# The last expert layer: dense pieces moved around the routing, placed rows loaded by five transfers, and products without readers on TensorE

**Profiler page.** One profiled execution on the slowest core, in us unless ns is written; L12 is line 12 of the kernel. 1 busy time (PEld: TensorE's weight loads), 2 busy tenths in 40 slices (PEclk: granted clock), 3 DMA queues, 4 the chain that ended last, 5 costly groups with the idle time before them and its releaser, 6 DMA issues. The chain is left out here.

```text
span 1198.5 us, 26072 instructions
## 1 busy us (share of the span) xinstructions
PE 974.3 (81%) x9518; PEld 625.7 (52%) x9518; DVE 887.1 (74%) x2003; ACT 789.0 (66%) x1503; POOL 566.8 (47%) x508
## 2 busy tenths in 40 slices
PE   2688888745999965698999889989989889579875
PEld 1355555522444432265666666666656657435464
DVE  7689899656666677598888898888888987454530
ACT  2266776867555553599898998989898988350031
POOL 4100000021778843376677776767677773120415
PEclk9799999956999986799999999999999999765588
DMA  7410120040000001011111111111111110230140
GB/s 260 70 15 15 16 27 0 2 151 1 27 20 23 17 1 23 10 27 24 28 29 29 28 21 21 25 19 29 28 28 29 21 26 11 106 137 1 55 130 24
DMA packets 76175, 46.52 MB, mean 39 GB/s; under 512 B 55096, under 2 KB 72999, under 8 KB 75246
## 3 DMA queue, kind: packets, MB, share of 16 engines
q1 hardware_dynamic: 74632, 42.32, 14.8%
q0 software_dynamic: 1440, 2.82, 0.7%
HBM read 26.44 MB, written 8.77 MB: 29 GB/s over the span
## 5 line engine op out<-in xcount | busy, mean ns | idle before, releaser
L1526 POOL TENSOR_TENSOR e_p_lo<-e_probs,e_p_hi 128x1024 f16<-128x1024 f32 x64 | 136.4, 2131 | 120.0 <-ACT e_probs L1819 120.0
L1885 DVE TENSOR_REDUCE e_neg_max<-e_row_scores 128x1 f32<-128x512 f32 x256 | 166.9, 681 | 7.1 <-PE e_row_scores L1598 6.3
L1817 ACT ACTIVATE e_p_hi<-e_scores 128x512 f16<-128x512 f32 x256 | 152.6, 596 | 10.3 <-PE e_scores L1702 7.0
L1509 POOL TENSOR_TENSOR e_raw<-e_raw,e_inv 128x512 f32<-128x512 f32 x90 | 93.2, 1042 | 73.9 <-DVE e_inv L1857 73.9
L1614 PE MATMUL e_mix<-e_v_cols,e_p_hi 128*128 128x65 f16 x1024 | 107.8, 193 | 21.0 <-POOL e_p_lo L1526 20.3
L1701 PE MATMUL e_scores<-e_q_stack,e_k_stack 128*128 128x256 f16 x512 | 124.1, 274 | 0.2 <-DMA e_q_high<-e_neg_rows 0.2
L1702 PE MATMUL e_scores<-e_q_high,e_k_high 128*128 128x256 f16 x512 | 123.7, 273 | 0.0
L1614 PEld LDWEIGHTS e_mix<-e_v_cols,e_p_hi 128*128 128x128 f16 x1024 | 95.0, 96 | 34.5 <-POOL e_p_lo L1526 31.3
L1598 PE MATMUL e_row_scores<-e_k_high,e_q_high 65*128 65x512 f16 x256 | 97.8, 389 | 16.6 <-DVE e_neg_max L1885 14.7
L1615 PE MATMUL e_mix<-e_v_cols,e_p_hi 128*128 128x64 f16 x1024 | 107.8, 195 | 0.0
L1616 PE MATMUL e_mix<-e_v_cols,e_p_lo 128*128 128x65 f16 x1024 | 107.2, 192 | 0.0
(11 more groups left out here) (392 smaller groups left out, 2865.0 us busy)
## 6 DMA issues: line engine op xcount, KB each, us to landing
e_k_high<-e_k_stack SPq DMA_DIRECT2D x64, 128.0 KB, 2.6
e_q_high<-e_q_stack SPq DMA_DIRECT2D x32, 128.0 KB, 2.6
w<-in_w SPq DMA_DIRECT2D x2, 2048.0 KB, 10.7
c_w<-in_w SPq DMA_DIRECT2D x17, 192.0 KB, 2.4
placed_scratch<-in_no_rows SPq DMA_DIRECT2D x1, 2313.0 KB, 19.0
a_mask_q<-in_mask_q SPq DMA_DIRECT2D x4, 512.0 KB, 7.7
a_mask_k<-in_mask_k SPq DMA_DIRECT2D x1, 2048.0 KB, 13.9
parts_scratch<-a_parts SPq DMA_DIRECT2D x8, 256.0 KB, 3.2
```

The lines of the kernel that those rows point to most:

```text
L1509: nc.gpsimd.tensor_tensor(raw[par][:, j], raw[par][:, j], bc(inv[:, HU * j:HU * j + HU], (P, HU, D1), 2), ALU.mult).then_inc(normed, 1)
L1526: nc.gpsimd.tensor_tensor(p_lo[buf][i][:], probs[i][:], p_hi[buf][i][:], ALU.subtract).then_inc(lo_done[i], 1)
L1817: act.activation(p_hi[p % 2][i][:, at, :], scores[n % SBANKS][:], ACT.Exp).then_inc(exp_done, 1)
L1885: dve.tensor_reduce(neg_max[buf][:, 2 * i + qt:2 * i + qt + 1], row_scores[qt % RBANKS][:], AX.X, ALU.max, negate=True).then_inc(max_done, 1)
```

**Timings so far.**

| | us |
|---|---|
| time, median of 3 (lowest, highest) | 1199.35 (1197.91, 1200.99) |
| the profiled execution's own time | 1200.32 |
| its span in the trace | 1198.5 |
| rank loop, first product to last comparison | 1065.99 to 1131.03 |
| last indirect transfer of the placed rows issued | 1138.49 |
| first product of the placed experts | 1152.07 |

**Task.**

```python
capacity = int(math.ceil(T / E * 1.25))            # 320 for T = 2048, E = 8
probs = jax.nn.softmax(tokens @ router_w.T, axis=-1)
top1_idx, top1_prob = jnp.argmax(probs, axis=-1), jnp.max(probs, axis=-1)
order = jnp.lexsort((-top1_prob, top1_idx))
...
keep_sorted = pos_in_group < capacity
final_e = jnp.where(keep, top1_idx, 0)
for e in range(E):
    h = jax.nn.relu(tokens @ W1[e] + b1[e])        # 128 -> 512
    y = h @ W2[e] + b2[e]                          # 512 -> 128
    out = out + jnp.where((final_e == e)[:, None], y, 0.0)
```

**Change tried.** Three more dense pieces (7 instead of 4) run before the turns of the routing's tables. `spin` issues products of 512 columns into a hidden bank that nothing reads: 6 before the turns, 5 behind them, and in the loop 1 or 2 behind each step that has no dense piece. A dense piece stands behind every third step instead of every second, and 12 of them instead of 8 are left for after the loop. The placed rows are loaded by five transfers with a semaphore each. VectorE takes the answers of chunk 1 behind the loop instead of in it.

```diff
+        arrived = [(placed_in, 0), (keep["wo0_in"], 16)] + [
+            (keep["loaded"][i], 16 * STACK_DMAS * len(range(i, B, RING))) for i in range(RING)]
...
+        FIRST, LEFT = FB + 3, 12
...
-            sp.dma_start(placed[:], io["placed"].rearrange("(t p) d -> p t d", p=P)[:, :, 0:D]).then_inc(placed_in, 16)
+            for g in range(-(-ST // 4)):
+                at = slice(4 * g, min(4 * g + 4, ST))
+                sp.dma_start(placed[:, at], io["placed"].rearrange("(t p) d -> p t d", p=P)[:, at, 0:D]).then_inc(arrived[g][0], 16)
...
+            def spin(n):
+
+                for _ in range(n):
+                    pe.matmul(hid[3][:], keep["ident16"][:], w1_hi[:, 0, :], start=True, stop=True)
+
             pe.wait_ge(w_lo_done, 1)
             pe.wait_ge(keep["w2_in"], 16)
-            for piece in pieces[:FB]:
+            for piece in pieces[:FIRST]:
                 run(piece)
+            pe.wait_ge(hid_taken, FB)
+            spin(6)
...
                     mm.then_inc(parts_turned, 1)
+            spin(5)
             pe.wait_ge(cleared, 4)
...
-            left = pieces[FB:]
+            left = pieces[FIRST:]
...
                 if n >= 2:
                     lose(n - 2)
-                if n % 2 and len(left) > 8:
+                if n % 3 == 2 and len(left) > LEFT:
                     run(left.pop(0))
+                else:
+                    spin(2 if n < 6 else 1)
...
-            pe.wait_ge(placed_in, 16)
             for g in range(-(-ST // 4)):
+                pe.wait_ge(arrived[g][0], arrived[g][1] + 16)
...
-                if n == FB - 1:
+                if n == FIRST - 1:
...
-                if n in (18, 34):
-                    rows_of_0((n - 18) // 16)
+                if n == 18:
+                    rows_of_0(0)
...
-            rows_of_0(NCHUNK - 2)
-            rows_of_0(NCHUNK - 1)
+            for c in range(1, NCHUNK):
+                rows_of_0(c)
```

**Predicted.** Bound: the hand-over between TensorE and VectorE in the rank loop, TensorE at 1.2 GHz. Terms minus 17.5 (loop), minus 3 (transfers) and minus 1.5 us (first products) sum to minus 22, from 1199.35 to 1177 us, range 1168 to 1193.

**After the run.** Faster: a run takes 1.5% less time than it did.

| | before | after |
|---|---|---|
| median (lowest to highest), us | 1198.63 (1197.43 to 1200.99) | 1180.65 (1179.04 to 1183.81) |
| executions | 4 | 4 |
| span of the profiled execution | 1198.5 | 1180.0 |

The ratio is 0.9851, with a 95% interval of 0.9823 to 0.9878: 18.0 us faster. 1177 was predicted, with a range of 1168 to 1193.

The account below looks back on a forecast made before the run.

Parts of the forecast that it names:

- The main cause: Rank loop: TensorE at granted clock 0.50 would run at 2.4 GHz, an answer piece costing about 1.03 us instead of 2.05.
- One reading: Ahead of the rank loop, kernel before: TensorE's clock was mostly 2.4 GHz and fell after the thin stretch (2.56 us busy).
- The moved pieces: Three dense pieces fill the stretch ahead of the loop; four more hidden pieces left for after it fit under the scatters.
- The clock stays at 2.4 GHz through the loop: Rank loop: dense pieces and readerless products keep TensorE at 2.4 GHz throughout, so VectorE becomes the limit most of the time.
- The loop term: Rank loop: VectorE's 21.6 us idle in front of 384-wide comparisons shrinks to some 4 us, minus 17.5 us.
- Five transfers: Load of placed rows: turning and splitting the first tiles overlaps arrival of the last, about minus 3 us of 11.1.
- First expert products at 2.4 GHz: Behind the load: transposes and first expert products run at 2.4 GHz because TensorE has hardly idled before, about minus 1.5 us.
- The way to the other side: Rank loop: clock falls all the same, some forty readerless products at 0.43 us add time, near 1206 us; chance of slower 0.11.

**Why the prediction was right, and where its terms were off.**

**The main cause, right.** The gain is TensorE's clock in the rank loop. The kernel before runs that loop at a granted clock of 0.50, with TensorE busy 59.7 of 65.0 us and without a break up to 1105 us, and VectorE idles 21.6 us in front of its 384-wide comparisons; after the change the clock is 1.00 up to about 1098 us and the idle time is 10.2 us. With the readerless products alone added to the kernel before, it took 1184.75 us instead of 1198.34: 13.6 us of an 18.0 us gain. With them alone taken out of the changed kernel, it took 1188.7 instead of 1180.65, at 0.50 from the loop's start on. One reading was slightly off: the prediction let the clock of the kernel before fall after the thin stretch ahead of the loop, and the trace has it fall inside, near 1063 us (16 turns take 1.06 us from 1061.03 on and 1.50 from 1062.34 on).

**The moved pieces, right in kind.** The prediction let the pieces' new places free the loop and let four of them hide under the scatters. They do hide: the last dense answers end before the placed rows arrive, for which TensorE still waits 1.50 us. But the two means overlap. Four kernels timed together show it:

| | pieces as before | pieces moved |
|---|---|---|
| no readerless products | 1198.34 | 1188.7 |
| readerless products | 1184.75 | 1181.7 |

The kernel at 1188.7 loads by five transfers, the others by one. So with the loop at 1.2 GHz the moved pieces and the split together are worth 9.6 us. From the issue of the load to the first expert product that kernel took 8.45 us instead of 11.12, so up to 2.7 of them may be the split's. With most of the loop at 2.4 GHz the moved pieces alone are worth 3.1 us.

**"The clock stays at 2.4 GHz through the loop": this step failed in part.** It held for about two thirds of the loop and fell at 1098.3, behind a pause of 0.91 us in which TensorE waits for VectorE to work out the first places. The loop term was minus 17.5 us, with 4 us of idle time left to VectorE. Measured from the first rank product to the issue of the load: minus 15.2 us, with 10.2 us left. These two do not belong together: the 384-wide comparisons gave only 11.4 us. The rest came from waits that the prediction had left out, in front of the narrower comparisons (5.1 to 1.6 us) and for TensorE's sums ahead of the first one (2.4 to 1.6 us). That the term came out near its 17.5 is in part luck. Five more readerless products in that pause kept the clock until about 1106 and brought the kernel to 1177.0 us, with 7.4 us left. So at least 2.8 us of the idle time left over is the clock's.

**Five transfers: minus 3 us forecast, at most a part of it found.** The forecast took the overlap of turning and arrival for free. From the issue to the first expert product it took 9.99 us, and 9.82 with one transfer put back. TensorE starts turning 2.6 us sooner (2.91 us after the issue instead of 5.53), but it gets the last ten tiles 0.8 us later, and it is the last that sets the start. Five issues hold the queue 2.58 us instead of 0.38; whether that makes the last tiles late was not tested. This trace is the longest, though: in four variants that also load by five transfers the same stretch took 8.39 to 9.17 us, and in the three kernels with one transfer 9.82 to 11.12. The kernel with one transfer put back took 1181.7 us against 1180.65, which lies within the spread. So the split probably gains about 1 us, which is not shown, and no run shows 3.

**First expert products at 2.4 GHz: minus 1.5 us forecast, none in the products.** TensorE did keep its clock into the turning. With one transfer put back that shows by itself: the 18 transposes took 2.94 us instead of 4.10. But with five transfers TensorE then waited 1.98 us for tiles and 1.35 us for the splitting, and the first products started at 1.2 GHz as before (0.27 us apart, until about 1139.4). With VectorE's pause in the loop filled, the tiles came closer together, the clock stayed at 1.00 and the products started 0.14 us apart: 8.39 us for the stretch.

**Not forecast: minus 2.4 us behind the first expert product.** From there to the end the profiled execution before took 46.43 us and the one after 44.01. The kernel before with only readerless products added, whose code is the same there, took 43.69, and the five other variants 42.3 to 44.7. In the execution before, VectorE waited 11.9 us in two waits for something outside the core's engines, by the code the landing of earlier answers' scatters. No other trace has such a wait. So these 2.4 us most likely belong to the one execution that was profiled and not to the change: its span of 1198.5 us was 1.9 above the median span of 31 others (1196.6).

**The way to the other side was real.** The prediction gave 1206 us if the clock fell all the same. With the eleven products ahead of the loop taken out and those in it kept, it did fall, and the kernel took 1201.5 us. That is the median of four executions, one of which took 1181.55 us. The eleven products ahead hold the clock at the loop's entry, those in the loop hold it inside: with the first alone it falls within 5 us (1185.96 us), with the second alone it fell 1.4 us behind the first rank product.

The Trainium skill, page "TensorE: Matmul & The Clock Gate", Part 1, says that the default state is throttled and that activity releases the throttle. The trace agrees where dense pieces in a row behind the loop bring 0.50 to 1.00 (from 1116.07 to about 1119.0 us). Activity as the profile's busy time counts it did not release it: with the products in the loop alone TensorE was busy 5.00 us of every 5 from 1070 to 1130 at 0.50.

**What to carry to other kernels.**

Where TensorE is the limit and its granted clock is 0.50, look at what it did just before the stretch: filling a thin stretch with products that nothing reads can be worth more than moving real work. It has to be done both ahead of the stretch and in it, and checked by the clock of the windows, since products that do not keep the clock only cost time (1201.5 us with those in the loop alone, 1188.7 without any). And a load split into several transfers pays in full only if the last part does not come later.

**What was not expected of the hardware.**

- A busy TensorE in the profile does not bring the clock back: with the products in the loop alone it was busy 5.00 us of every 5 from 1070 to 1130 at a granted clock of 0.50, and the same mix, with the thin stretch ahead of it filled, held 1.00 from 1066 to 1098. What TensorE did in the few microseconds ahead of the loop decided for tens of microseconds.
- The fall comes late and under load. In the same kernel, with the gaps of 1.60 us ahead of the turns and about 1.2 us behind them left open, the clock fell at about 1068.3 us, in the middle of the second pair of readerless products.
- One program can take two times, 20 us apart: 1181.55 and 1201.3 to 1202.4 us for the kernel with products in the loop alone, about 1179 (3 of 31, with the mean clock of the changed kernel) and 1198 for the kernel before. It may be that the clock then lasts into the loop by chance. But no such execution was profiled, and the kernel with the eleven products ahead alone entered at 1.00 and lost it within 5 us, so this stays open.
